# A two-layer attention and feed-forward kernel on one core: two curves moved in front of ScalarE's odd gate activation, and VectorE's first gate product moved two combining steps ahead

## The chip, the cores and the metric

The kernel runs on one core of a Trainium2 chip. The metric is the device time of the launch in microseconds; smaller is better. An execution of the kernel is also profiled, and its trace gives the start and length of each instruction on each engine. TensorE appears there as PE (matmuls) and PEld (weight loads), VectorE as DVE, ScalarE as ACT, GpSimd as POOL, and SyncE's DMA queue as SPq.

## What is computed

Two layers on 512 tokens of width 512. Layer 0 is a quantised product with a context and then a gated feed-forward block whose weights come as 4-bit codes with a scale for each block of 64. Layer 1 is cross-attention (32 heads, 8 key-value heads) and a mixture of 16 routed and one shared expert. The change lies in the feed-forward block of layer 0:

```
def dequant_nf4(q, absmax, shape):
    w = NF4_CODE[q.reshape(-1)]              # 16 values
    w = w.reshape(-1, BLOCK) * absmax[:, None]
    return w.reshape(shape)
...
x = x + _L0_xattn_ref(_layernorm(x), ctx_4096, ...)
# _L0_ffn_ref, on xl = _layernorm(x); M = 1792
g = jnp.einsum('bsh,mh->bsm', xl, Wg)
u = jnp.einsum('bsh,mh->bsm', xl, Wu)
h = jax.nn.silu(g) * u
x = x + jnp.einsum('bsm,hm->bsh', h, Wd)
x = x + _L1_xattn_ref(_layernorm(x), ctx_4096, ...)
x = x + _L1_ffn_ref(_layernorm(x), ...)
```

## The kernel before

Every engine has its program written out by hand, in order, and the programs meet only at semaphores; what stands earlier on an engine runs earlier. The 1792 columns of the feed-forward block are cut into 14 units of 128, taken in 7 pairs: pair i has the even unit 2i and the odd unit 2i + 1. A unit's 1536 weights in each of 128 partitions (gate, up, down) are not looked up in the table: they are a polynomial of the code, built from six curves and six combining steps.

**SyncE** loads the codes of a unit (`load_codes`, L324) and its block scales (`load_absmax`, L331). The codes of unit u wait until four curves of unit u - 1 are issued, in a queue that is also held by the scales.

**ScalarE** computes the curves (`curves`, L504; 128 x 1536, square or absolute value). Their order is a, aa, b, bend, b1, b0. Only "a", "b" and "bend" read the codes. The curves of all units share their buffers, so a curve waits until VectorE has read the curve of the same name of the unit before: "a" waits for combining step 1 of that unit, "aa" for step 2, "b" for 3, "bend" for 4, "b1" for 5. "a" also waits for its codes. ScalarE further computes the gate activation of a unit (`activate_gate`, L509), which waits for TensorE's gate half. Between these it does work of the next layer that was drawn into the pairs: value copies in pair 0 (`ctx_values_hi`, L443), and in pairs 1 to 6 the copies and squares of projected keys (`copy_keys`, L443 and L524), their normalisation (`norm_keys`, L530) and, after TensorE has transposed them, their scaling (`keys_hi`, L536).

**VectorE** does the six combining steps of a unit (`combine_term`, L1186), each in two halves of 128 x 768. Step 1 waits for the "bend" curve, step 2 for "aa", step 3 for "b0". It also computes the gate product (`activate`, L1273: the activated gate times up), which waits for the activation and for TensorE's up half and is inserted between the steps of the next unit; the keys' norms (`key_rms`, L1277 and eight small operations); and the low part of the scaled keys (`keys_lo`, L1288), which waits for ScalarE's scaling.

**TensorE** does for each unit the gate and up matmuls (L808, 16 rows in the trace), which wait for all six combining steps of that unit, and the down projection (L815, 8 rows), which waits for the gate product. Between the two stand, in an even unit, the key projection (L750; values in pair 0), and in an odd one the key transposes (L828):

```
gate_up(2 * i, 0)
project_keys(i - 1, ctx_rows(i - 1))     # pair 0: project_ctx_values(6, 4)
down(2 * i, 0)
gate_up(2 * i + 1, 1)
transpose_keys(i - 1, (KV0, KV1))        # pair 0: project_ctx_values(7, 7)
down(2 * i + 1, 1)
```

Behind pair 6 TensorE goes on with the key projections of the last context tiles, then come layer norm, the attention of eight groups (with GpSimd) and the 20 expert blocks; nothing of that is edited.

Of the kernel before, what the change touches and what calls it, by code (L numbers as in the profile page):

```python
# [49 lines left out]
NC = len(CURVES)  # L50
# [30 lines left out]
def bass_xattn_ffn_two_layers(nc, x, ctx, ctx_t, quant, codes, absmax, wk, wv, wq, wo, norms,  # L81
# [6 lines left out]
    with ctxs:  # L88
# [196 lines left out]
        def accumulator(u):  # L285

            return w0[0] if isinstance(u, int) and u == 0 else acc_buf
# [10 lines left out]
        def ctx_keys(part, z):  # L298
            return lambda h: KTc[part][:, 4 * h:4 * h + 4, bass.ds(z * P, P)]
# [141 lines left out]
        def _(act):  # L441
# [39 lines left out]
            def curves(i, b, which):  # L481

                u = 2 * i + b
                order = FIRST_ORDER if isinstance(u, int) and u == 0 else CURVE_ORDER
                acc = accumulator(u)
                source = {"a": code_buf[b], "b": code_buf[b], "bend": code_buf[b], "aa": a_buf, "b1": acc, "b0": acc}
                target = {"a": a_buf, "b": acc, "bend": bend_buf, "aa": aa_buf, "b1": b1_buf, "b0": acc}

                last_reader = {"a": 1, "aa": 2, "b": 3, "bend": 4, "b1": 5}
                for j in which:  # L490
                    name = order[j]
                    if name == "a":
                        act.wait_ge(codes_loaded[b], 16 * (i + 1))
                    if name in last_reader and (not isinstance(u, int) or u > 0):
                        act.wait_ge(terms_combined, 2 * TERMS * (u - 1) + 2 * last_reader[name])
                    if name == "b" and isinstance(u, int) and u == 1:

                        act.wait_ge(ln_transposed, KD)
                    if name == "aa":
                        act.wait_ge(curves_ready, NC * u + order.index("a") + 1)  # L500
                    if name in ("b1", "b0"):
                        act.wait_ge(curves_ready, NC * u + order.index("b") + 1)
                    f = CURVE_ORDER.index(name)
                    nc.scalar.activation(target[name], source[name], ACT.Abs if name == "bend" else ACT.Square, scale=CURVES[name][0],  # L504
                                         bias=curve_b[:, f:f + 1]).then_inc(curves_ready, 1)

            def activate_gate(u):
                act.wait_ge(gate_done, u + 1)
                nc.scalar.activation(gate_act, GATE, ACT.Silu, scale=NF4_LEAD).then_inc(gate_activated, 1)  # L509
# [6 lines left out]
            def copy_keys(z, buf=0, free=1, banks=(KV0, KV1)):  # L516

                for h in range(2):
                    act.wait_ge(k_projected, 2 * z + h + 1)

                    wait_past(act, k_transposed, 2 * (z + 1 - free))
                    copy(k_raw[buf][:, 4 * h:4 * h + 4, :], banks[h].rearrange("p (a b) -> p a b", a=4), INV, k_copied)
                act.wait_ge(k_copied, 2 * z + 2)
                nc.scalar.activation(k_sq[buf], k_raw[buf], ACT.Square).then_inc(k_squared, 1)  # L524

            def norm_keys(z, buf=0):

                act.wait_ge(k_rstd, z + 1)
                for h in range(KVH):
                    nc.scalar.activation(k_raw[buf][:, h, :], k_raw[buf][:, h, :], ACT.Copy, scale=k_r[buf][:, h:h + 1]).then_inc(k_normed, 1)  # L530

            def keys_hi(z, dst, banks):

                for h in range(2):
                    act.wait_ge(k_transposed, 2 * z + h + 1)
                    nc.scalar.activation(dst(h), banks[h].rearrange("p (a b) -> p a b", a=4), ACT.Copy,  # L536
                                         scale=w_qk[:, 0:1]).then_inc(k_hi, 1)

            def ctx_values_hi(z):
                values_hi(z, ctx_values(0, z), VALUE_BANKS[z])  # L540

            def pair(i, last=False):

                with_keys = not isinstance(i, int) or i > 0
                activate_gate(2 * i)
                if not last:
                    curves(i + 1, 0, range(0, 5 if with_keys else 2))
                if with_keys:
                    copy_keys(i - 1)
                else:  # L550
                    ctx_values_hi(6)
                if not last:
                    curves(i + 1, 0, range(5 if with_keys else 2, NC))
                activate_gate(2 * i + 1)
                if with_keys:
                    norm_keys(i - 1)
                else:
                    ctx_values_hi(7)
                if not last:
                    curves(i + 1, 1, range(0, 2))  # L560
                if with_keys:
                    keys_hi(i - 1, ctx_keys(0, i - 1), (KV0, KV1))
                if not last:
                    curves(i + 1, 1, range(2, NC))

            ctx_values_hi(0)
            act.wait_ge(wk_loaded, 16)
# [534 lines left out]
        def _(dve):  # L1102
# [59 lines left out]
            def combine_term(i, b, d):  # L1162
                u = 2 * i + b
                order = FIRST_ORDER if isinstance(u, int) and u == 0 else CURVE_ORDER
                w, acc = w0[b], accumulator(u)
                o, in0, scalar, in1, op0, op1, curve = (
                    (bend_buf, bend_buf, BEND_FLOOR, a_buf, ALU.max, ALU.add, "bend"),
                    (bend_buf, aa_buf, AA_FLOOR, bend_buf, ALU.max, ALU.add, "aa"),
                    (w, b1_buf, B1_SHIFT, acc, ALU.add, ALU.mult, "b0"),
                    (w, bend_buf, SUM_SHIFT, w, ALU.add, ALU.mult, None),  # L1170
                    (w, b1_buf, B1_FLOOR, w, ALU.max, ALU.add, None),
                    (w, w, LAST_SHIFT, absmax_buf, ALU.add, ALU.mult, None))[d]
                if curve is not None:
                    dve.wait_ge(curves_ready, NC * u + order.index(curve) + 1)
                if d == 2:

                    wait_past(dve, down_done, u - 1)
                if d == TERMS - 1:
                    dve.wait_ge(absmax_loaded, 32 * (u + 1))

                for c in range(2):
                    r = slice(c * HALF, (c + 1) * HALF)

                    if d in (1, 3, 4, 5):
                        dve.wait_ge(terms_combined, 2 * (TERMS * u + d - 1) + c + 1)
                    vec.scalar_tensor_tensor(o[:, r], in0[:, r], scalar, in1[:, r], op0, op1).then_inc(terms_combined, 1)  # L1186
# [13 lines left out]
            def ctx_values_lo(z):  # L1200
                values_lo(z, ctx_values(0, z), ctx_values(1, z), VALUE_BANKS[z])
# [67 lines left out]
            def activate(u, b):  # L1269

                dve.wait_ge(gate_activated, u + 1)
                dve.wait_ge(up_done, u + 1)
                vec.scalar_tensor_tensor(h0[b], UP, NF4_LEAD, gate_act, ALU.mult, ALU.mult).then_inc(h_ready, 1)  # L1273

            def key_rms(z, buf=0):
                dve.wait_ge(k_squared, z + 1)
                n = step.did(vec.tensor_reduce(k_ss[:, :], k_sq[buf], AX, ALU.add))  # L1277
                yield
                step.wait(n)
                n = step.did(vec.tensor_scalar(k_v[:, :], k_ss[:, :], 1.0 / HD, RMS_EPS, ALU.mult, ALU.add))  # L1280
                yield
                step.wait(n)
                yield from rsqrt(k_r[buf][:, :], k_v[:, :], k_t[:, :], k_rstd)
# [7 lines left out]
            def pair(i, last=False):  # L1291
                with_keys = not isinstance(i, int) or i > 0
                for d in range(TERMS):
                    combine_term(i, 1, d)
                    if d == 4:
                        activate(2 * i, 0)
                    if d == 4 and not with_keys:
                        ctx_values_lo(6)
                norm = key_rms(i - 1) if with_keys else iter(())
                for d in range(TERMS):  # L1300
                    if not last:
                        combine_term(i + 1, 0, d)
                    if d == 1:
                        run(norm)
                    if d == 4:
                        activate(2 * i + 1, 1)
                if with_keys:
                    keys_lo(i - 1, ctx_keys(0, i - 1), ctx_keys(1, i - 1), (KV0, KV1))
                else:
                    ctx_values_lo(7)  # L1310
# [346 lines left out]
```

## Time and profile before

| | us |
|---|---|
| median of 3 runs | 977.19 |
| lowest and highest run | 975.2, 981.34 |
| the profiled execution | 980.71 |
| its span, first to last instruction | 978.6 |
| feed-forward block of layer 0, in the span | 63.0 to 274.6 |

The profiled execution's mean granted TensorE clock is 0.982 of full speed. Times in the rows are microseconds from the start of the span. In a timeline a row is a run of like instructions: its start, its length from the first start to the last end, the engine and line, and in brackets how long the engine stood before it and for whom. `xN` counts instructions; one f32 matmul in the code is two of them.

### The profile page before, as it was taken

To read this page: it belongs to the slowest core of one execution; us is meant where nothing else is said; L and a number is where in the kernel's file an instruction comes from. 1 tells how busy PE (TensorE), PEld (TensorE's weight loads), DVE (VectorE), ACT (ScalarE), POOL (GpSimd) and SP (SyncE) were. 2 spreads that over 40 slices of the span, in tenths; PEclk is the share of its full clock that TensorE was granted. 3 is DMA by queue.
4 is the path that set the end of the run, shared out by engine and by line. 5 is a ranking of instruction groups with operands and counts; after the bars stand their busy time and mean duration, and the time that the engine had idled before them with its cause. 6 is when DMAs were issued, how large, how long until landed. Compare 5 with 4: busy or idle time off the path is not lost.

```text
span 978.6 us, 14227 instructions
## 1 busy us (share of the span) xinstructions
PE 898.5 (92%) x4247; PEld 425.5 (43%) x4248; DVE 764.0 (78%) x1366; ACT 636.3 (65%) x936; POOL 220.3 (23%) x147
## 2 busy tenths in 40 slices
PE   2998999999999968899999999999998978999998
PEld 1443444444445423454444445454544434434443
DVE  7998798989675474788788887888888875777776
ACT  6764898788357567777777787777777725333331
POOL 0000000000000015444545445454545520000000
PEclk9999999999999998999999999999999998999999
DMA  8523333432201017887777767876679861222301
GB/s 329 174 79 91 103 102 92 129 97 64 76 0 65 1 24 153 168 160 134 166 143 147 167 128 158 171 156 135 123 146 181 154 193 65 97 97 96 109 20 44
DMA packets 222212, 115.86 MB, mean 118 GB/s; under 512 B 203232, under 2 KB 203232, under 8 KB 222176
## 3 DMA queue, kind: packets, MB, share of 16 engines
q1 hardware_dynamic: 222176, 115.41, 49.8%
q8 instruction: 19, 0.31, 0.1%
q14 instruction: 17, 0.14, 0.0%
HBM read 64.01 MB, written 1.05 MB: 66 GB/s over the span
## 4 chain that ended last, share of the span: by engine, by line
issue 59%; POOL 20%; PE 17%; DVE 2%; ACT 1%; DMA 0%; POOLq 0%; SPq 0%; DVEq 0%; ACTq 0%
POOL arena L437 20%; PE psum L750 17%; ACT arena L443 1%; DMA arena<-wo 0%; DVE arena L1433 0%; DVE arena L1524 0%; POOLq L436 0%; DVE arena L1155 0%; SPq L372 0%; ACT arena L683 0%; DVE arena L1366 0%; DVE row_max L1406 0%; DVE bn L1138 0%; DVE arena L1425 0%; DVE arena L1533 0%
## 5 line engine op out<-in xcount | busy, mean ns | idle before, releaser
L750 PE MATMUL psum<-arena 128*128 128x512 f16 x2640 | 603.7, 382 | 30.6 <-DVE arena L1360 9.5
L750 PEld LDWEIGHTS psum<-arena 128*128 128x128 f16 (+1 forms) x2640 | 255.5, 98 | 345.4 <-issue 50.7
L437 POOL TENSOR_TENSOR arena<-arena 128x768 f16<-128x768 f32 x128 | 218.7, 1709 | 568.5 <-ACT arena L443 568.5
L443 ACT ACTIVATE arena<-arena 128x768 f16<-128x768 f32 (+2 forms) x220 | 193.4, 899 | 101.4 <-DVE arena L1530 72.5
L683 ACT ACTIVATE arena<-psum,neg_max,rq_now 128x768 f32<-128x768 f32 x128 | 126.9, 991 | 86.8 <-DVE neg_max L1415 85.0
L1406 DVE TENSOR_REDUCE row_max<-psum 128x1 f32<-128x768 f32 x128 | 122.1, 954 | 54.8 <-PE psum L975 54.1
L1186 DVE SCALAR_TENSOR_TENSOR arena<-arena 128x768 f32<-128x768 f32 x168 | 148.5, 952 | 12.6 <-ACT arena L504 12.5
L974 PE MATMUL psum<-arena 128*128 (+1 forms) x384 | 134.9, 386 | 3.2 <-ACT arena L683 3.0
L504 ACT ACTIVATE arena<-arena,curve_b 128x1536 f32<-128x1536 int32 (+1 forms) x84 | 127.5, 1566 | 3.4 <-DVE arena L1186 2.7
L443 ACT ACTIVATE arena<-psum 128x512 f16<-128x512 f32 (+3 forms) x126 | 72.2, 585 | 74.7 <-PE psum L750 63.7
L975 PE MATMUL psum<-arena 128*128 (+1 forms) x384 | 106.2, 277 | 0.0
L1433 DVE SCALAR_TENSOR_TENSOR arena<-psum,inv_sum,arena 128x512 f32<-128x512 f32 x128 | 95.4, 745 | 4.6 <-PE psum L750 2.6
L808 PE MATMUL psum<-arena 128*128 128x512 f32 x224 | 98.4, 592 | 0.0
L815 PE MATMUL psum<-arena 128*128 128x512 f32 x112 | 57.9, 666 | 11.3 <-DVE arena L1273 11.3
L808 PEld LDWEIGHTS psum<-arena 128*128 128x128 f32 x224 | 42.6, 190 | 53.2 <-issue 52.4
L1438 DVE SCALAR_TENSOR_TENSOR arena<-arena 128x1536 f16<-128x1536 f32 x20 | 35.1, 1757 | 35.2 <-ACT arena L443 35.2
L974 PEld LDWEIGHTS psum<-arena 128*128 (+1 forms) x384 | 37.9, 99 | 48.0 <-ACT arena L683 5.4
L1524 DVE SCALAR_TENSOR_TENSOR arena<-psum,combine,arena 128x512 f32<-128x512 f32 x80 | 54.3, 743 | 0.0
L975 PEld LDWEIGHTS psum<-arena 128*128 (+1 forms) x384 | 38.0, 99 | 14.4
L815 PEld LDWEIGHTS psum<-arena 128*128 128x128 f32 x112 | 22.9, 210 | 39.0 <-issue 28.7
L1366 DVE SCALAR_TENSOR_TENSOR arena<-arena 128x1024 f16<-128x1024 f32 x16 | 20.2, 1260 | 15.9 <-ACT arena L443 15.9
L1415 DVE TENSOR_SCALAR neg_max<-row_max,rq_now 128x1 f32<-128x1 f32 x128 | 27.4, 214 | 6.4 <-DVE rq_v L1381 1.2
(125 smaller groups left out, 548.9 us busy)
## 6 DMA issues: line engine op xcount, KB each, us to landing
arena<-experts SPq DMA_DIRECT2D x20, 768.0 KB, 4.3
arena<-codes SPq DMA_DIRECT2D x14, 768.0 KB, 5.9
arena<-absmax SPq DMA_DIRECT2D x28, 384.0 KB, 5.0
arena<-wq SPq DMA_DIRECT2D x8, 1024.0 KB, 6.2
arena<-wo SPq DMA_DIRECT2D x16, 512.0 KB, 4.6
arena<-ctx_t SPq DMA_DIRECT2D x2, 1024.0 KB, 10.7
arena<-wv SPq DMA_DIRECT2D x2, 1024.0 KB, 12.7
arena<-ctx SPq DMA_DIRECT2D x2, 1024.0 KB, 15.0
```

The source lines that it names most:

```text
L437: pool.tensor_tensor(lo, probs[n % 2], hi, ALU.subtract).then_inc(probs_split, 1)
L443: nc.scalar.activation(o, i, ACT.Copy, scale=scale).then_inc(done, 1)
L504: nc.scalar.activation(target[name], source[name], ACT.Abs if name == "bend" else ACT.Square, scale=CURVES[name][0], bias=curve_b[:, f:f + ...
L683: nc.scalar.activation(probs[n % 2], SCORE[n % 2], ACT.Exp, scale=rq_now[:, h * TT + s:h * TT + s + 1], bias=neg_max[:, n % 4:n % 4 + 1], ...
L750: m = nc.tensor.matmul(o, lhs(a, k), rhs(b, k), start=first and n == 0, stop=last and n == total - 1)
L808: m = nc.tensor.matmul(o, w0[b][:, c + k * P:c + (k + 1) * P], xnT32[:, k, :], start=k == 0, stop=k == KD - 1)
L815: m = nc.tensor.matmul(DOWN[t], h0[b][:, t * P:(t + 1) * P], w0[b][:, 2 * D:3 * D], start=first, stop=True, skip_group_check=True)
L974: nc.tensor.matmul(o[:, 0:CTX], q, key_head(KTc[kb], g, b * CTX, CTX), start=p == 0, stop=p == parts - 1)
L975: m = nc.tensor.matmul(o[:, CTX:KEYS], q, key_head(KTl[kb], g, b * (KEYS - CTX), KEYS - CTX), start=p == 0, stop=p == parts - 1)
L1186: vec.scalar_tensor_tensor(o[:, r], in0[:, r], scalar, in1[:, r], op0, op1).then_inc(terms_combined, 1)
L1406: return step.did(vec.tensor_reduce(row_max[:, c], SCORE[n % 2], AX, ALU.max))
L1433: vec.scalar_tensor_tensor(x_res[:, s, :], PROJ[h % 2], inv_sum[:, c:c + 1], x_res[:, s, :], ALU.mult, ALU.add)\
```

## The change

ScalarE: in `pair`, the first two curves ("a", "aa") of the odd unit of the next pair stand in front of the odd gate activation instead of behind the key normalisation (behind the value copies in pair 0); the next two ("b", "bend") take their place, and the last two stay behind the key scaling. VectorE: in `pair(0)` alone, the gate product of unit 0 stands behind combining step 3 of unit 1 instead of behind step 5.

```
                 if not last:
                     curves(i + 1, 0, range(5 if with_keys else 2, NC))
+                    curves(i + 1, 1, range(0, 2))
                 activate_gate(2 * i + 1)
                 if with_keys:
                     norm_keys(i - 1)
                 else:
                     ctx_values_hi(7)
                 if not last:
-                    curves(i + 1, 1, range(0, 2))
+                    curves(i + 1, 1, range(2, 4))
                 if with_keys:
                     keys_hi(i - 1, ctx_keys(0, i - 1), (KV0, KV1))
                 if not last:
-                    curves(i + 1, 1, range(2, NC))
+                    curves(i + 1, 1, range(4, NC))
...
                 for d in range(TERMS):
                     combine_term(i, 1, d)
-                    if d == 4:
+                    if d == (4 if with_keys else 2):
                         activate(2 * i, 0)
```

On VectorE in pair 0, before, from the first combining step of unit 1: ten halves, the product, the value remainders, and then the last step of unit 1 with five steps of unit 2.

```order
L1186 SCALAR_TENSOR_TENSOR arena<-arena 128x768 x10
L1273 SCALAR_TENSOR_TENSOR arena<-psum,arena 128x512
L1198 SCALAR_TENSOR_TENSOR arena<-psum,arena 128x512 x2
L1186 SCALAR_TENSOR_TENSOR arena<-arena 128x768 x12
L1273 SCALAR_TENSOR_TENSOR arena<-psum,arena 128x512
```

The same place now (lines are one further on):

```order
L1187 SCALAR_TENSOR_TENSOR arena<-arena 128x768 x6
L1274 SCALAR_TENSOR_TENSOR arena<-psum,arena 128x512
L1187 SCALAR_TENSOR_TENSOR arena<-arena 128x768 x4
L1199 SCALAR_TENSOR_TENSOR arena<-psum,arena 128x512 x2
L1187 SCALAR_TENSOR_TENSOR arena<-arena 128x768 x12
L1274 SCALAR_TENSOR_TENSOR arena<-psum,arena 128x512
```

The product (L1273, now L1274) stands behind six halves instead of ten; the last step of unit 1 has the same instructions ahead of it as before.

On ScalarE from the last four curves of unit 2 in pair 0 to the normalisation of keys in pair 1, before: L504 are curves, L509 gate activations, L443 and L524 copies and squares, L530 key normalisation, L536 key scaling.

```order
L504 ACTIVATE arena<-arena,curve_b 128x1536 x4
L509 ACTIVATE arena<-psum 128x512
L443 ACTIVATE arena<-psum 128x512 x2
L504 ACTIVATE arena<-arena,curve_b 128x1536 x6
L509 ACTIVATE arena<-psum 128x512
L504 ACTIVATE arena<-arena,curve_b 128x1536 x5
L443 ACTIVATE arena<-psum 128x512 x2
L524 ACTIVATE arena<-arena 128x1024
L504 ACTIVATE arena<-arena,curve_b 128x1536
L509 ACTIVATE arena<-psum 128x512
L530 ACTIVATE arena<-arena,k_r 128x128 x8
L504 ACTIVATE arena<-arena,curve_b 128x1536 x2
```

The same place now:

```order
L504 ACTIVATE arena<-arena,curve_b 128x1536 x6
L509 ACTIVATE arena<-psum 128x512
L443 ACTIVATE arena<-psum 128x512 x2
L504 ACTIVATE arena<-arena,curve_b 128x1536 x4
L509 ACTIVATE arena<-psum 128x512
L504 ACTIVATE arena<-arena,curve_b 128x1536 x5
L443 ACTIVATE arena<-psum 128x512 x2
L524 ACTIVATE arena<-arena 128x1024
L504 ACTIVATE arena<-arena,curve_b 128x1536 x3
L509 ACTIVATE arena<-psum 128x512
L530 ACTIVATE arena<-arena,k_r 128x128 x8
L504 ACTIVATE arena<-arena,curve_b 128x1536 x2
```

Two curves have come in front of each odd activation (the first and the third L509 here), and two fewer stand behind it. The numbers of instructions are the same; TensorE's, GpSimd's and SyncE's programs are unchanged.

## Rows read from the trace of the kernel before

**Rows 1.** The page's groups: halves of VectorE, curves of ScalarE (busy us, mean ns | idle before).

```profile
L1186 DVE SCALAR_TENSOR_TENSOR arena<-arena 128x768 f32<-128x768 f32 x168 | 148.5, 952 | 12.6 <-ACT arena L504 12.5
...
L504 ACT ACTIVATE arena<-arena,curve_b 128x1536 f32<-128x1536 int32 (+1 forms) x84 | 127.5, 1566 | 3.4 <-DVE arena L1186 2.7
```

**Rows 2.** Windows by pair, 0 to 3 and 6: length, busy us of each engine, granted clock.

```profile
63.00:99.70 36.70, 32.98 (x98) 14.40 (x97) 30.34 (x38) 19.89 (x18) 0.00 (x0) 0.95 0.37 105
99.70:131.80 32.10, 29.07 (x81) 12.74 (x80) 27.47 (x40) 29.34 (x32) 0.00 (x0) 0.95 0.31 91
131.80:158.70 26.90, 26.90 (x81) 12.31 (x80) 24.68 (x37) 20.91 (x26) 0.00 (x0) 1.00 0.35 101
158.70:189.80 31.10, 28.75 (x82) 12.84 (x81) 28.24 (x41) 28.40 (x31) 0.00 (x0) 0.95 0.41 116
...
247.70:274.60 26.90, 26.90 (x81) 12.23 (x80) 14.43 (x25) 8.43 (x16) 0.00 (x0) 1.00 0.16 48
```

**Rows 3.** Waits from 63.0 to 274.6 us: total, times, longest.

```profile
ACT arena L509 <- PE psum L808: 32.4, 10, 6.1
...
DVE arena L1186 <- ACT arena L504: 12.5, 8, 5.4
PE psum L815 <- DVE arena L1273: 11.3, 5, 3.7
```

**Rows 4.** Timeline of pair 0 and the start of pair 1.

```profile
69.50 8.77 DVE L1186 SCALAR_TENSOR_TENSOR arena<-arena 128x768 f32<-128x768 f32 x10
...
69.96 5.34 PE L750 MATMUL psum<-arena 128*128 128x512 f16 x24
...
78.19 0.69 DVE L1273 SCALAR_TENSOR_TENSOR arena<-psum,arena 128x512 f32<-128x512 f32 x1
...
79.02 5.37 PE L815 MATMUL psum<-arena 128*128 128x512 f32 x8 [3.72 <-DVE arena L1273]
...
79.99 10.51 DVE L1186 SCALAR_TENSOR_TENSOR arena<-arena 128x768 f32<-128x768 f32 x12
...
84.23 7.03 PE L808 MATMUL psum<-arena 128*128 128x512 f32 x16
...
91.09 5.34 PE L750 MATMUL psum<-arena 128*128 128x512 f16 x24
...
96.27 3.60 PE L815 MATMUL psum<-arena 128*128 128x512 f32 x8
...
96.97 9.10 ACT L504 ACTIVATE arena<-arena,curve_b 128x1536 f32<-128x1536 int32 x6
...
103.17 8.78 DVE L1186 SCALAR_TENSOR_TENSOR arena<-arena 128x768 f32<-128x768 f32 x10 [5.37 <-ACT arena L504]
```

**Rows 5.** Timeline of pair 1: the two down projections and the odd product.

```profile
112.60 3.70 PE L815 MATMUL psum<-arena 128*128 128x512 f32 x8 [0.68 <-DVE arena L1273]
...
125.83 0.68 DVE L1273 SCALAR_TENSOR_TENSOR arena<-psum,arena 128x512 f32<-128x512 f32 x1
...
126.57 5.40 PE L815 MATMUL psum<-arena 128*128 128x512 f32 x8 [2.18 <-DVE arena L1273]
```

**Rows 6.** Timeline from the odd product of pair 2 to that of pair 3.

```profile
154.42 0.69 DVE L1273 SCALAR_TENSOR_TENSOR arena<-psum,arena 128x512 f32<-128x512 f32 x1 [0.29 <-PE psum L808]
...
155.17 3.70 PE L815 MATMUL psum<-arena 128*128 128x512 f32 x8
...
157.78 1.41 DVE L1288 SCALAR_TENSOR_TENSOR arena<-psum,w_qk,arena 128x512 f32 x2 [0.93 <-ACT arena L536]
...
161.03 8.78 DVE L1186 SCALAR_TENSOR_TENSOR arena<-arena 128x768 f32<-128x768 f32 x10 [1.84 <-ACT arena L504]
...
183.80 0.68 DVE L1273 SCALAR_TENSOR_TENSOR arena<-psum,arena 128x512 f32<-128x512 f32 x1
```

**Rows 7.** Window behind the gap of pair 1: TensorE busy first, granted clock third from the end.

```profile
126.50:130.00 3.50, 3.43 (x5) 1.62 (x6) 3.07 (x5) 3.50 (x4) 0.00 (x0) 0.59 0.04 12
```

**Rows 8.** The page's DMA issues: codes, KB each, us to landing.

```profile
arena<-codes SPq DMA_DIRECT2D x14, 768.0 KB, 5.9
```

More of the change, by code:

```diff
@@ L553, in pair @@
                     curves(i + 1, 0, range(5 if with_keys else 2, NC))
+                    curves(i + 1, 1, range(0, 2))
                 activate_gate(2 * i + 1)
@@ L559, in pair @@
                 if not last:
-                    curves(i + 1, 1, range(0, 2))
+                    curves(i + 1, 1, range(2, 4))
                 if with_keys:
@@ L563, in pair @@
                 if not last:
-                    curves(i + 1, 1, range(2, NC))
+                    curves(i + 1, 1, range(4, NC))
             ctx_values_hi(0)
@@ L1294, in pair @@
                     combine_term(i, 1, d)
-                    if d == 4:
+                    if d == (4 if with_keys else 2):
                         activate(2 * i, 0)
```

## The prediction, made before the changed kernel was run

> **What bounds the kernel now.** I read the page's groups first. VectorE's combining halves (L1186, 952 ns each) and ScalarE's curves (L504, 1566 ns) are the costly groups that the change touches, and VectorE stood 12.5 us in front of the halves, for the curves [rows 1]. All of this lies in the first feed-forward layer, so next come the windows cut at the start of each of its seven pairs, 63.0 to 274.6 us [rows 2]. The reader is to see two kinds of pair. Pairs 2, 4 and 6 take 26.90 us, TensorE busy throughout at granted clock 1.00 (2 and 6 are shown). Pairs 1, 3 and 5 take 32.1, 31.1 and 31.0 us, at 0.94 to 0.95 (1 and 3 are shown). Pair 0 is longer, with other work in it. The waits of this stretch name the cause [rows 3]: TensorE stands 11.3 us in 5 places, each in front of a down projection (L815), for VectorE's gate product (L1273). VectorE's 12.5 us for curves lie wholly here, and ScalarE stands 32.4 us in front of its gate activations (L509), for TensorE. So ScalarE waits with curves still to do, and VectorE later waits for those curves. The gaps cost more than their length: after 2.18 us of standing, eight matmuls of the down projection took 5.40 us [rows 5] instead of 3.60 [rows 4], and the granted clock of that stretch is 0.59 [rows 7], which is a part at 1.2 GHz among 2.4. I call the 1.8 us a half-rate tail. The 3.72 us gap of pair 0 has one too (5.37 us) [rows 4]; the 0.68 us gap of pair 1 has none (3.70 us) [rows 5].
>
> **The change, second edit (VectorE, pair 0).** No instruction is added; the product of unit 0 changes places with four of the ten combining halves in front of it. Ten halves took 8.77 us and one takes 0.95 [rows 1, 4], so one is issued every (8.77 - 0.95) / 9 = 0.87 us. The six that stay in front start at 69.50, so the product starts at 74.7 instead of 78.19 and ends at 75.4. TensorE is busy until 69.96 + 5.34 = 75.3, so the down projection starts at 75.5 instead of 79.02 [rows 4]: 3.5 us earlier, without a tail, 3.44 us long (96.27 to 99.7 [rows 2, 4]). But what follows it, the gate and up matmuls of unit 1 (L808), needs the last combining step of unit 1, and that is not moved: the same instructions stand in front of it. It ends at 79.99 + 0.87 + 0.95 = 81.8 as before; 84.23 can become 81.95, no earlier. The wait moves: TensorE is free at 79.0 and stands 3.0 us there. That gap lies between 2.18 and 3.72 us, which both had a tail, so I charge 1.8 us: the next product starts at 81.95 + 6.86 + 1.8 = 90.6, against 91.09 (6.86 is 84.23 to 91.09). This edit is worth 0.5 us, or 2.3 if the gap has no tail. Pair 0 ends at 99.2 instead of 99.7.
>
> **First edit (ScalarE).** Again nothing is added: two of the twelve curves of a pair move in front of the odd activation, where ScalarE was standing. They wait for the first two combining steps of the next even unit, which VectorE does early in the second half of a pair; their codes are loaded long before (third rival). In pair 0 they find the longest standing, 6.1 us [rows 3]. Behind the last value copy only four curves are left instead of six, and the one that VectorE waits for ("bend") is the second, not the fourth. From 96.97 six curves take 9.10, so they are issued every (9.10 - 1.57) / 5 = 1.51 us: the fourth ends at 103.07, and VectorE starts at 103.17 [rows 1, 4]. Now VectorE starts two curves (3.0) and pair 0's 0.5 us earlier: at 99.7. From there VectorE ran without standing to the odd product at 125.83, 22.66 us later [rows 4, 5]; so the product starts at 122.3, and the down projection, 0.74 us behind it [rows 5], at 123.0. TensorE gets there by its own pace 155.17 - 131.8 = 23.4 us after the pair's start [rows 2, 6], at 122.6. It stands 0.4 us instead of 2.18 and 0.68 (the even product of the pair, 3.5 us earlier, is no longer waited for). At 0.4 us I charge no tail. Pair 2 starts 3.53 us later (155.17 to 158.7), at 126.6 instead of 131.8.
>
> From pair 2 on each engine is taken at its own pace. TensorE: 26.90 us a pair. VectorE: from one odd product to the next 183.80 - 154.42 = 29.38, in which it stood 0.93 us for the scaled keys (L536) and 1.84 for curves [rows 6], so 26.61 of work. The 1.84 goes, because two of the curves are already done. The 0.93 stays: the scaled keys still stand behind two curves, only other ones. With 0 to 0.93 of it VectorE needs 26.6 to 27.5 us, against TensorE's 26.90. Taken at 0.45, it is 0.15 us too slow in each of pairs 2 to 5, 0.6 us in all (0 to 2.5). So the two engines are nearly even, and the slow pairs vanish: the layer ends at 126.6 + 5 x 26.90 + 0.6 = 261.7 instead of 274.6. **Sum: 12.9 us** = 0.5 (pair 0) + 4.7 (pair 1) + 4.2 and 4.1 (pairs 3 and 5 down to 26.90) - 0.6. Of it 5.4 are three half-rate tails that are no longer paid. Behind the layer nothing is edited, and TensorE goes on directly with key projections, so the rest shifts as a whole.
>
> The profiled execution took 980.71 us for a span of 978.6; the sum makes that 967.8. The median of the runs shown is 977.19, 3.5 us below it, the size of two tails; should the median execution pay fewer tails than the profiled one, it has less to win. I don't know that, and take 12.0 instead of 12.9 from the median: **965.2 us**. Ends: 15.3 us (no tail in pair 0, VectorE never late) gives 961.9; 11.0 us (VectorE 0.63 late in each of four pairs) gives 966.2; with the 3.5 us less for tails as well it is 969.7.
>
> **Rivals.** (1) *The clock falls in the small gaps as well.* Gaps of 0.2 to 0.5 us remain in front of the odd down projections, behind short transposes. If three of them have a tail, 5.4 us come back: 965.2 + 5.4 = 970.6. Against it: the 0.68 us gap of pair 1 with its 3.70 us [rows 5]. The Trainium skill speaks for it: TensorE: Matmul & The Clock Gate, section "A second HAM failure mode: psum-queue depth-cycling", says that small idles between groups of matmuls, frequent enough, make the clock go to and fro between its two states. By that rule the result is this rival's; by the row it is the forecast.
>
> (2) *The wait for curves turns into a wait for scaled keys.* If these come 2.5 us or more behind VectorE, instead of 0.93, its pair is 29.1 us again, as the mean of 26.9 and 31.1 is now; only pair 0 and pair 1 are won, about 5 us: 972. Against it: the curves in front of them wait for combining steps 3 and 4 of a unit whose fifth VectorE has done by then.
>
> (3) *Slower: the odd activation is held by a load.* The first moved curve waits for its codes, and behind it on ScalarE's queue stand the activation, the normed keys that TensorE transposes, and the scaled keys. The codes of unit 5 are requested when unit 3's "bend" is done, at 99.6, and land 5.9 us later [rows 8]; the curve's turn comes near 115 (pair 1 starts at 99.2, its gate half is done at 102.8, then come six curves and the key copies), and it could start near 118 without making the product at 122.3 late. So it decides only from some 19 us of landing. At 25 us each of five pairs would pay 6 us and a tail, 34.7 us in place of a mean of 29.0: 28 us slower, 1005. The Trainium skill, Perfetto Trace Analysis, section "Tensor Engine Instruction (MATMUL, LD_WEIGHTS)", states that ScalarE and VectorE are strictly first in, first out; so the activation can't pass the curve. The trace agrees: ScalarE stood 32.4 us in front of activations [rows 3], with curves behind them that it could have done.
>
> (4) *The gap of pair 0 has no tail:* 1.8 us more, 963.4.
>
> **How the numbers follow.** Forecast 0.70 (own range 962 to 968), rival 4 0.14, rival 1 0.08, rival 2 0.05, rival 3 0.03. The range 960.5 to 971.5 takes in the forecast with its ends, rival 4 and rival 1; rivals 2 and 3 and what I haven't thought of lie outside. 1% is 9.8 us, about what a measurement of this kernel can tell from no change, so 967.4 is the border. Nine tenths of the forecast (0.63) and rival 4 (0.14) lie below it: 0.77 faster. The rest of the forecast, rival 1 and rival 2 make 0.20 within 1%; rival 3 is the 0.03 slower.
>
> **What would show it.** In the windows by pair: all of pairs 2 to 6 near 27 us at clock 1.00, no alternation. In the waits: VectorE on L504 from 12.5 to under 4 us, TensorE on the gate product from 11.3 to under 2, and a new wait near 3 us of TensorE for combining steps, near 79 us, with matmuls at half rate behind it. ScalarE's standing in front of odd activations under 1 us. Wrong it would be if pairs of 31 us remain, if matmuls at half rate follow gaps under 1 us, or if the stages behind the layer don't keep their length.

## The result, and the profile after

The changed kernel takes 961.96 us (median of 4 runs, 961.18 to 963.82) where the kernel before takes 977.87 beside it (4 runs, 975.2 to 981.34): 15.9 us, or 1.6%, between the medians. The ratio on record, which isn't the quotient of the medians, is 0.9847, and its interval, 0.9819 to 0.9875, lies below 0.99 as a whole. The forecast was 965.2. The profiled execution took 961.18 us for a span of 959.0, at a mean granted clock of 0.990 (before: 980.71, 978.6, 0.982). All rows of the changed kernel stand one line further on: L1187 are the combining halves, L1274 the gate product, L809 the gate and up matmuls, L816 the down projection.

The page's groups that answer to [rows 1] (busy us, mean ns | idle before, and what ended it): the instructions cost what they cost, and VectorE's standing for curves fell from 12.5 to 2.2 us.

```profile
L1187 DVE SCALAR_TENSOR_TENSOR arena<-arena 128x768 f32<-128x768 f32 x168 | 148.4, 952 | 2.3 <-ACT arena L504 2.2
...
L504 ACT ACTIVATE arena<-arena,curve_b 128x1536 f32<-128x1536 int32 (+1 forms) x84 | 127.8, 1566 | 5.2 <-DVE arena L1187 4.4
```

The windows by pair of the changed kernel, pairs 0 to 3 and 6 (length, busy us of each engine, granted clock third from the end), answer to [rows 2]. The alternation is gone: pairs of 27.3 and 26.9 us, all at clock 1.00. The layer runs from 63.07 to 259.99 us in the span, 196.92 instead of 211.55.

```profile
63.10:97.40 34.30, 31.41 (x97) 13.63 (x96) 30.17 (x38) 23.10 (x20) 0.00 (x0) 1.00 0.40 111
97.40:124.70 27.30, 26.95 (x81) 12.32 (x80) 26.48 (x39) 26.09 (x29) 0.00 (x0) 1.00 0.31 92
124.70:151.60 26.90, 26.90 (x81) 12.32 (x80) 25.66 (x38) 24.25 (x28) 0.00 (x0) 1.00 0.41 118
151.60:178.90 27.30, 26.93 (x82) 12.33 (x81) 26.59 (x40) 25.02 (x28) 0.00 (x0) 1.00 0.40 115
...
233.10:260.00 26.90, 26.90 (x82) 12.23 (x81) 15.78 (x26) 8.79 (x17) 0.00 (x0) 1.00 0.22 64
```

The waits from 63.1 to 260.0 us (total, times, longest) answer to [rows 3]. TensorE's 11.3 us for gate products are 1.3 now, ScalarE's 32.4 us before its activations are 17.3. A wait of 2.6 us is new: TensorE stands once for a combining step. And VectorE waits 2.9 us in 6 times for scaled keys (L536).

```profile
ACT arena L509 <- PE psum L809: 17.3, 12, 5.2
...
DVE arena L1289 <- ACT arena L536: 2.9, 6, 0.8
PE psum L809 <- DVE arena L1187: 2.6, 1, 2.6
...
DVE arena L1187 <- ACT arena L504: 2.2, 1, 2.2
PE psum L816 <- DVE arena L1274: 1.3, 4, 0.4
```

The timeline of pairs 0 and 1 (start, length, engine and line, in brackets the standing before it) answers to [rows 4, 5]:

```profile
74.70 0.68 DVE L1274 SCALAR_TENSOR_TENSOR arena<-psum,arena 128x512 f32<-128x512 f32 x1
...
75.53 3.67 PE L816 MATMUL psum<-arena 128*128 128x512 f32 x8 [0.25 <-DVE arena L1274]
...
79.97 10.51 DVE L1187 SCALAR_TENSOR_TENSOR arena<-arena 128x768 f32<-128x768 f32 x12
...
81.84 7.13 PE L809 MATMUL psum<-arena 128*128 128x512 f32 x16 [2.65 <-DVE arena L1187]
...
83.62 3.25 ACT L504 ACTIVATE arena<-arena,curve_b 128x1536 f32<-128x1536 int32 x2 [1.69 <-DVE arena L1187]
...
86.78 0.58 ACT L509 ACTIVATE arena<-psum 128x512 f32<-128x512 f32 x1
...
94.69 5.96 ACT L504 ACTIVATE arena<-arena,curve_b 128x1536 f32<-128x1536 int32 x4
...
97.75 8.78 DVE L1187 SCALAR_TENSOR_TENSOR arena<-arena 128x768 f32<-128x768 f32 x10 [2.23 <-ACT arena L504]
...
116.54 0.60 ACT L509 ACTIVATE arena<-psum 128x512 f32<-128x512 f32 x1 [0.58 <-PE psum L809]
...
120.42 0.69 DVE L1274 SCALAR_TENSOR_TENSOR arena<-psum,arena 128x512 f32<-128x512 f32 x1
...
121.16 3.70 PE L816 MATMUL psum<-arena 128*128 128x512 f32 x8 [0.35 <-DVE arena L1274]
```

Read from the top: the first product at 74.70 lets the down projection start 3.49 us earlier. Its wait comes back in front of unit 1's gate and up matmuls (81.84, 2.65 us). The two moved curves (83.62) lie where ScalarE stood. They fill a little more than that: the first waited 1.69 us for VectorE's combining step, so the activation behind them (86.78) is 1.08 us earlier than before (87.86), while TensorE's gate and up matmuls start 2.39 us earlier. The other 1.3 us the activation is held by the curves. Then four curves instead of six follow the value copies, VectorE starts unit 3 at 97.75 instead of 103.17, and TensorE stands 0.35 us instead of 2.18 in front of the odd down projection, with no matmul at half rate behind it (3.70 us).

The timeline from pair 2 to pair 3 answers to [rows 6]: VectorE waits 0.78 us for scaled keys, then goes on with combining halves without the 1.84 us for curves, and TensorE stands 0.37 us in front of the next odd down projection.

```profile
150.53 1.41 DVE L1289 SCALAR_TENSOR_TENSOR arena<-psum,w_qk,arena 128x512 f32 x2 [0.78 <-ACT arena L536]
...
151.85 8.77 DVE L1187 SCALAR_TENSOR_TENSOR arena<-arena 128x768 f32<-128x768 f32 x10
...
175.36 3.70 PE L816 MATMUL psum<-arena 128*128 128x512 f32 x8 [0.37 <-DVE arena L1274]
```

So the layer is 14.6 us shorter: 2.25 in pair 0, 4.83 in pair 1, and 3.77 and 3.78 in pairs 3 and 5. The span, though, is 19.6 us shorter. The other 5 us lie behind the layer, in one place: the stretch from the first to the 13th softmax exponential of the attention, which took 43.35 us before and 38.11 after. The experiments show whether that belongs to the change.

### The profile page after: what moved, and what is told of

It is laid out like the page before. It is cut to its first block, busy times and chain, and to the rows that moved or that the text cites. A ratio compares the mean times of both kernels' runs of the same rounds, so it can differ in the third digit from the quotient of the medians.

```text
span 959.0 us, 14228 instructions
## 1 busy us (share of the span) xinstructions
PE 887.4 (93%) x4248; PEld 422.0 (44%) x4248; DVE 764.8 (80%) x1366; ACT 636.8 (66%) x936; POOL 220.2 (23%) x147
## 4 chain that ended last, share of the span: by engine, by line
issue 58%; POOL 21%; PE 17%; DVE 2%; ACT 1%; DMA 1%; POOLq 0%; SPq 0%; DVEq 0%; ACTq 0%
POOL arena L437 21%; PE psum L751 17%; ACT arena L443 1%; DMA arena<-wo 1%; DVE arena L1434 0%; DVE arena L1525 0%; POOLq L436 0%; DVE arena L1156 0%; SPq L372 0%; ACT arena L684 0%; DVE arena L1367 0%; DVE row_max L1407 0%; DVE bn L1139 0%; DVE arena L1426 0%; DVE arena L1534 0%
## 5 line engine op out<-in xcount | busy, mean ns | idle before, releaser
L443 ACT ACTIVATE arena<-arena 128x768 f16<-128x768 f32 (+2 forms) x220 | 193.4, 898 | 100.7 <-DVE arena L1531 72.5
L1187 DVE SCALAR_TENSOR_TENSOR arena<-arena 128x768 f32<-128x768 f32 x168 | 148.4, 952 | 2.3 <-ACT arena L504 2.2
L504 ACT ACTIVATE arena<-arena,curve_b 128x1536 f32<-128x1536 int32 (+1 forms) x84 | 127.8, 1566 | 5.2 <-DVE arena L1187 4.4
L443 ACT ACTIVATE arena<-psum 128x512 f16<-128x512 f32 (+3 forms) x126 | 72.6, 585 | 73.6 <-PE psum L751 62.5
L809 PE MATMUL psum<-arena 128*128 128x512 f32 x224 | 98.5, 593 | 2.6 <-DVE arena L1187 2.6
L809 PEld LDWEIGHTS psum<-arena 128*128 128x128 f32 x224 | 42.5, 190 | 56.2 <-issue 51.9
L816 PE MATMUL psum<-arena 128*128 128x512 f32 x112 | 51.0, 598 | 1.3 <-DVE arena L1274 1.3
L816 PEld LDWEIGHTS psum<-arena 128*128 128x128 f32 x112 | 20.7, 190 | 24.3 <-issue 20.1
## 6 DMA issues: line engine op xcount, KB each, us to landing
arena<-wv SPq DMA_DIRECT2D x2, 1024.0 KB, 12.8
```

The costliest lines, as they stand in the source:

```text
L443: nc.scalar.activation(o, i, ACT.Copy, scale=scale).then_inc(done, 1)
L809: m = nc.tensor.matmul(o, w0[b][:, c + k * P:c + (k + 1) * P], xnT32[:, k, :], start=k == 0, stop=k == KD - 1)
L816: m = nc.tensor.matmul(DOWN[t], h0[b][:, t * P:(t + 1) * P], w0[b][:, 2 * D:3 * D], start=first, stop=True, skip_group_check=True)
```

## The experiments

Theory: the two curves give the bulk (VectorE is no longer held by them), the product only moves a wait, and a part of the gain is matmuls that no longer run at 1.2 GHz. The rivals: the product gives much of it; or the whole 19.6 us belong to the change, the attention's part too. Edits are against the changed kernel unless said. "Layer" is the layer's length in the profiled execution, 196.92 above. The versions with one run are read by their layer and its rows; a single time shows little by itself.

| | median us (runs) | ratio to before, interval | layer us |
|---|---|---|---|
| curves only | 966.21 (5) | 0.9905, 0.9872 to 0.9938 | 199.2 |
| product only | 977.03 (10) | 0.9999, 0.9979 to 1.0019 | 210.95 |
| before again | 976.32 (10) | 0.9999, 0.997 to 1.0029 | 207.84 |
| after again | 963.97 (4) | 0.9863, 0.9823 to 0.9903 | 198.64 |
| four curves | 980.18 (1) | before beside it 976.28 | 214.64 |
| pair 0's curves as before | 969.04 (1) | the same | 203.11 |
| values later | 963.69 (1) | the same | 195.72 |
| keys earlier | 963.98 (1) | the same | 197.82 |
| values later, keys earlier | 960.03 (6) | 0.9824, 0.9801 to 0.9847 | 194.94 |
| after, third | 963.19 (6) | 0.9855, 0.9831 to 0.9879 | 196.90 |

**Curves only** (the product as before the change):

```diff
-                    if d == (4 if with_keys else 2):
+                    if d == 4:
```

> The first edit alone (the two curves moved, VectorE's first product left behind combining step 5). Theory (the curves were the cause of the slow pairs, the product only moves a wait): pair 0 stays as before the change, 36.6 us with a gap near 3.7 us in front of its first down projection and matmuls at 1.2 GHz behind it; VectorE starts unit 3 3.0 us earlier than before the change, pairs 1 to 6 take 26.9 to 27.5 us, the layer ends near 262.2 instead of 274.6, and the time is about 2.3 us above the changed kernel's: 964 to 965. Rival (the slow pairs go only if VectorE also starts earlier by the product's move): pairs of 31 us remain, time 969 or more.

Windows of its pairs 0 to 3:

```profile
63.30:99.90 36.60, 32.88 (x97) 14.31 (x96) 30.34 (x38) 23.14 (x20) 0.00 (x0) 0.95 0.37 106
99.90:127.20 27.30, 26.95 (x82) 12.32 (x80) 26.45 (x39) 26.11 (x29) 0.00 (x0) 1.00 0.31 91
127.20:154.10 26.90, 26.90 (x82) 12.33 (x80) 25.65 (x38) 24.29 (x28) 0.00 (x0) 1.00 0.39 115
154.10:181.40 27.30, 26.91 (x81) 12.33 (x80) 26.59 (x40) 25.06 (x28) 0.00 (x0) 1.00 0.40 119
```

Pair 0 is as long as before (36.6 us at clock 0.95, [rows 2]); pairs 1 to 3 are those of the full change. The layer ends at 262.51 us and is 12.4 us shorter: the curves alone make all that pairs 1 to 6 gain. The layer was forecast well (its end near 262.2), the time was not: 966.21 us lies above the 964 to 965 expected.

**Product only** (against the kernel before):

```diff
-                    if d == 4:
+                    if d == (4 if with_keys else 2):
```

> The second edit alone (product behind combining step 3 in pair 0, curves as before the change). Theory: the wait moves to the gate and up matmuls of unit 1, which start at 81.8; if the matmuls behind that gap run at 2.4 GHz as in the changed kernel's profile, pair 0 ends at 97.4 instead of 99.7 and the layer is 2.3 us shorter; if part of them runs at 1.2 GHz, 0.5 us shorter. The slow pairs 1, 3 and 5 stay at 31 to 32 us. Time 975.5 to 977.5. Rival (most of the gain is the product's): layer over 6 us shorter, time under 972.

TensorE's timeline in pair 0, and the window of the matmuls behind its new gap:

```profile
75.60 3.67 PE L815 MATMUL psum<-arena 128*128 128x512 f32 x8 [0.24 <-DVE arena L1273]
...
81.91 8.80 PE L808 MATMUL psum<-arena 128*128 128x512 f32 x16 [2.64 <-DVE arena L1186]
```

```profile
81.90:90.70 8.80, 8.79 (x17) 3.80 (x18) 8.64 (x10) 0.69 (x2) 0.00 (x0) 0.81 0.61 179
```

The gap is the one of the changed kernel (2.64 us), but here the 16 matmuls took 8.80 us instead of 7.13, at a granted clock of 0.81, which is a part at 1.2 GHz among 2.4, as in [rows 7]. Pair 0 is 0.6 us shorter, and the time doesn't move: the product by itself moves a wait.

**Before again, after again** (both unchanged, on one chip with the two above):

> The kernel before, unchanged, with a second profile. Question: do the 5 us that the changed kernel's profile also gained behind the layer, between the first and the thirteenth softmax exponential of the attention, belong to the change? Theory (they are the spread of single executions: the profiled execution before had more matmuls at 1.2 GHz there): this profile need not show the 43.35 us from the first to the thirteenth exponential again, and the layer is 211.6 us long again within 1 us, with four gaps followed by matmuls at 1.2 GHz. Rival (the change brings them): 43.35 us again within 0.5.

> The changed kernel, unchanged, with a second profile. Layer 196.9 us again within 0.5. Question: is the absence of matmuls at 1.2 GHz behind the 2.65 us gap of pair 0 fixed or by chance? Fixed: the gate and up matmuls of unit 1 take 7.13 us again. By chance: they may take up to 8.8 us, and the layer is up to 1.8 us longer. From the first to the thirteenth exponential of the attention: 38.1 us if that is the changed kernel's own, otherwise anything from 38 to 43.4.

TensorE's down projections in the kernel before, of this execution:

```profile
79.08 6.68 PE L815 MATMUL psum<-arena 128*128 128x512 f32 x8 [3.72 <-DVE arena L1273]
...
127.95 3.70 PE L815 MATMUL psum<-arena 128*128 128x512 f32 x8 [2.17 <-DVE arena L1273]
...
184.25 3.70 PE L815 MATMUL psum<-arena 128*128 128x512 f32 x8 [1.99 <-DVE arena L1273]
```

This is the miss that teaches most. I expected a layer of 211.6 us again, with matmuls at half rate behind each large gap. The gaps are there, 2.17 instead of 2.18 us in pair 1 [rows 5], but only the first has slow matmuls behind it; the three others took 3.70 us instead of 5.40, and the layer is 207.84 us. Its pairs 2 to 5 take 27.38, 28.91, 27.39 and 28.92, a mean of 28.15 where the first profile had 28.98. So the slow matmuls are no fixed cost of a gap: the same code has them in one execution and not in the next. The changed kernel varies too. After its 2.64 us gap the matmuls now took:

```profile
81.88 8.83 PE L809 MATMUL psum<-arena 128*128 128x512 f32 x16 [2.64 <-DVE arena L1187]
```

These profiles also answer for the 5 us behind the layer. The windows from the first to the 13th exponential, of before, after, before again and after again, in this order:

```profile
355.50:398.85 43.35, 34.73 (x174) 15.84 (x173) 25.19 (x51) 29.42 (x48) 19.71 (x12) 0.88 0.67 137
```

```profile
341.03:379.14 38.11, 30.98 (x167) 14.37 (x166) 26.67 (x51) 29.43 (x49) 19.74 (x12) 0.93 0.76 152
```

```profile
352.06:391.81 39.75, 30.18 (x167) 14.42 (x168) 26.58 (x51) 29.49 (x49) 19.73 (x12) 0.96 0.74 145
```

```profile
342.80:382.81 40.01, 33.46 (x173) 15.37 (x172) 25.91 (x51) 29.50 (x49) 19.73 (x12) 0.89 0.73 148
```

The kernel before needs 43.35 in one execution and 39.75 in another, the changed one 38.11 and 40.01, and the other profiles 39.7 to 41.8. The first pair of profiles happens to stand at the two ends of this spread, which is luck. So nothing shows this part of the 19.6 us to belong to the change: the unchanged kernel moves by 3.6 us there by itself.

**Four curves** in front of the odd activation, none between the normalisation and the scaling:

```diff
-                    curves(i + 1, 1, range(0, 2))
+                    curves(i + 1, 1, range(0, 4))
...
-                if not last:
-                    curves(i + 1, 1, range(2, 4))
```

> Four curves instead of two in front of the odd activation (a, aa, b, bend; none left between the key normalisation and the key scaling). Theory (two curves fit where ScalarE stood; what stands in front of the activation holds it and all behind it, in order): bend waits for combining step 4 of the even unit, so the odd activation comes 3 to 4 us later than in the changed kernel (pair 1: near 120.3 instead of 116.54), the key transposes wait for the normalisation behind it, the odd down projections start 2.5 to 4 us later in pairs 1 to 5, and TensorE has gaps in front of the transposes: pairs of 29.5 to 32.5 us, layer 210 to 222 us, time 974 to 990. Rival (VectorE is late anyway, so the activation has room for all four): layer within 2 us of the changed kernel's 196.9 to 198.6.

The timeline of its pair 1 (lines two less than in the changed kernel):

```profile
119.75 1.57 ACT L504 ACTIVATE arena<-arena,curve_b 128x1536 f32<-128x1536 int32 x1 [0.16 <-DVE arena L1185]
...
121.24 0.58 ACT L509 ACTIVATE arena<-psum 128x512 f32<-128x512 f32 x1
...
121.71 2.43 ACT L530 ACTIVATE arena<-arena,k_r 128x128 f32<-128x128 f32 x8
...
124.29 1.06 PE L827 MATMUL psum<-ident,arena 128*128 128x128 f32 x8 [2.54 <-ACT arena L530]
```

The window of that pair, and TensorE's wait for the normed keys in the whole layer:

```profile
99.20:128.60 29.40, 26.86 (x81) 12.19 (x80) 26.10 (x38) 24.61 (x28) 0.00 (x0) 1.00 0.35 99
```

```profile
PE psum L827 <- ACT arena L530: 12.8, 5, 2.6
```

The activation comes at 121.24 instead of 116.54. Of these 4.7 us, 1.8 are not the curves': pair 1 begins that much later here (99.2 instead of 97.4), as the matmuls behind the gap of pair 0 took 8.83 us. Counted from the pair's start, the activation is 2.9 us later, about the 3.0 that two more curves take. With it come the normed keys: TensorE stands 12.8 us in 5 places, now for these (L530), before the transposes. The layer is 16.0 us longer than in the execution with two curves that has the same slow matmuls in pair 0 ("after again"), and 3.1 to 6.8 longer than in the two of the kernel before. This is the ordering that the slower rival rested on, set off by hand: the activation stands behind a curve in ScalarE's queue and waits for it.

**Pair 0's curves as before the change**, all other pairs changed:

```diff
-                    curves(i + 1, 1, range(0, 2))
+                    curves(i + 1, 1, range(0, 2 if with_keys else 0))
...
-                    curves(i + 1, 1, range(2, 4))
+                    curves(i + 1, 1, range(2 if with_keys else 0, 4))
```

> The changed kernel, but in pair 0 the curves stay behind the odd activation; pairs 1 to 5 have the two curves in front. Theory (the two engines are nearly even, so a late start of VectorE is paid once, by pair 1, and not again): VectorE starts unit 3 3.0 us later than in the changed kernel, pair 1 takes 30.3 us, or 32 with matmuls at 1.2 GHz behind its gap, pairs 2 to 6 stay at 26.9 to 27.4; layer 3.0 to 4.9 us longer than the changed kernel's, time 965 to 969. Rival (the gain of pairs 3 and 5 rests on the head start that VectorE gets in pair 0): pairs of 29 to 31 us stay after pair 1, layer 205 or more.

Its windows of pairs 1 and 2:

```profile
100.50:130.90 30.40, 27.38 (x81) 12.16 (x80) 26.63 (x39) 30.18 (x32) 0.00 (x0) 1.00 0.28 81
130.90:157.80 26.90, 26.90 (x81) 12.32 (x80) 25.48 (x38) 22.93 (x27) 0.00 (x0) 1.00 0.42 118
```

VectorE's start on unit 3:

```profile
103.96 8.78 DVE L1187 SCALAR_TENSOR_TENSOR arena<-arena 128x768 f32<-128x768 f32 x10 [5.37 <-ACT arena L504]
```

VectorE starts unit 3 after 5.37 us of standing, as before the change [rows 4], and pair 1 takes 30.40 us; from pair 2 on all is as in the changed kernel. So VectorE's late start is a debt of one place, paid once in pair 1, and pairs 3 and 5 owe their 31 us to the curves of their own neighbours. The layer is 6.2 us longer than 196.92, where 3.0 to 4.9 was expected: the slow matmuls came in pair 0, behind the 2.65 us gap (10.20 us for the 16, pair 0 37.43 us), and not behind the 1.81 us gap of pair 1, where I had allowed for them.

**Values later**: the value remainders behind unit 1's last combining step, not in front of it.

```diff
-                    if d == 4 and not with_keys:
+                    if d == 5 and not with_keys:
                         ctx_values_lo(6)
```

> The changed kernel, with VectorE's two value remainders of pair 0 (1.2 us) moved behind the last combining step of unit 1. Theory (after the change the last combining step sets the start of unit 1's gate and up matmuls, not the product): they start 1.2 us earlier, at 80.6 instead of 81.84, after a gap of 1.4 us; pair 0 takes 33.2 us instead of 34.4 without matmuls at 1.2 GHz behind the gap, and the layer is 1.2 us shorter, 195.7 (by up to 1.8 more where the other kernel had such matmuls). Rival (something else holds these matmuls): they start at 81.8 again.

TensorE's timeline in pair 0:

```profile
80.85 7.13 PE L809 MATMUL psum<-arena 128*128 128x512 f32 x16 [1.44 <-DVE arena L1187]
```

The gap shrinks from 2.65 to 1.44 us and the start of unit 1 moves from 81.84 to 80.85, which is 1.20 us earlier counted from the layer's start (63.07 and 63.28): it is VectorE's last combining step that sets it, as the prediction had it. The layer is 1.2 us shorter.

**Keys earlier**: one curve fewer in front of the key scaling.

```diff
-                    curves(i + 1, 1, range(2, 4))
+                    curves(i + 1, 1, range(2, 3))
...
-                    curves(i + 1, 1, range(4, NC))
+                    curves(i + 1, 1, range(3, NC))
```

> The changed kernel, with the key scaling one curve earlier: behind b instead of behind bend. Theory (what VectorE still waits for, 2.5 us in five pairs, is the key scaling, and it makes the odd products 0.35 us late in pairs 3 and 5): VectorE's waits for the key scaling fall under 0.5 us in all, the gaps in front of the odd down projections of pairs 3 and 5 go, these pairs take 26.9 us; layer 0.7 us shorter, 196.2 (198.0 with matmuls at 1.2 GHz in pair 0). Rival (the wait turns into one for the bend curve, which now stands behind the scaling): VectorE waits as long for curves, and the layer is as long as before.

Its waits over the layer:

```profile
PE psum L816 <- DVE arena L1274: 0.6, 2, 0.3
...
DVE arena L1289 <- ACT arena L536: 0.4, 1, 0.4
```

VectorE's wait for scaled keys falls from 2.9 to 0.4 us, and pairs 2 to 6 are all 26.90 us: the 0.4 us that pairs 3 and 5 still had over TensorE's own pace was this wait. (The layer is longer than the 196.92 above only by pair 0, whose matmuls behind the gap took 8.83 us.)

**Values later and keys earlier**, timed beside the changed kernel on one chip:

> The changed kernel with both further moves: key scaling one curve earlier and the value remainders behind the last combining step of unit 1. Theory (the two savings lie at different places on TensorE's path and add): pair 0 33.2 us, pairs 2 to 6 26.9, layer 195.0 without matmuls at 1.2 GHz behind the gap of 1.4 us; 1.9 us less than the changed kernel, or 3.6 less than an execution of it that has such matmuls; time 959 to 962. Rival (they don't add, because the earlier start of unit 1 finds VectorE late again): layer 195.7 or more.

> The changed kernel beside the version with both further moves, on the same chip. Layer 196.9 us, or 198.6 with matmuls at 1.2 GHz behind the gap of pair 0; time 961 to 965.

The two edits together take 960.03 us against 963.19: 3.2 us between the medians, 2.0 us between the layers (194.94 and 196.90). The intervals of the two ratios overlap, so that this version beats the changed kernel is likely and not shown by the times; that it beats the kernel before is shown.

## Why the prediction came out as it did

*The moved wait.* Right in place and cause: the down projection started at 75.53 (75.5 forecast), and unit 1's gate and up matmuls at 81.84 (81.95), held by the last combining step, as "values later" shows by moving it. The gap was 2.65 us instead of 3.0, mostly because the down projection in front of it took 3.67 us and not 3.44.

*The half-rate tail behind it, 1.8 us.* Wrong for the profiled execution, which was rival 4's: 7.13 us for the 16 matmuls, no tail, and edit 2 worth 2.25 us instead of 0.5. The step that failed is the reason given for the charge, that gaps of 2.18 and 3.72 us had a tail and so one between them would: it took one execution for a rule. As a size it was good: in five of the seven profiles that have this gap the tail is there, 1.7 us in four and 3.1 in the fifth. (1.7 is the size in the first profile too: a down projection behind the transposes takes 3.70 us at full speed [rows 6], so 5.40 is 1.7 more, and the three tails of the sum are 5.1 us, not 5.4.) With 1.7 ("after again") the layer is 198.64, and 211.55 - 198.64 = 12.9 is the sum of the prediction.

*Two curves, pair 1.* Right. VectorE started at 97.75; the 99.7 forecast, less the tail not paid and the shorter gap, is 97.6. The odd product came 22.67 us later (22.66), the gap was 0.35 us (0.4) without a tail, and the pair won 4.83 us (4.7). "Curves only" shows that these alone make it.

*Pairs 2 to 6.* Right in cause and near in size: 26.90 and 27.3, with 0.8 us left over TensorE's pace where 0.6 was charged, spread otherwise: 0.4 each in pairs 3 and 5 and nothing in the others. VectorE waited 2.9 us in 6 times for scaled keys; the mean of 0.48, where 0.45 was taken, hides waits of 0.17 to 0.78, and the 0.78 us stand just ahead of the two pairs with a gap. "Keys earlier" shows the cause. Rival 2's 2.5 us did not come near.

*Rival 1, the clock in small gaps.* It did not occur: the down projections behind gaps of 0.24 to 0.69 us take 3.67 or 3.70 us in every profile here, so none has slow matmuls. The Trainium skill, TensorE: Matmul & The Clock Gate, section "A second HAM failure mode: psum-queue depth-cycling", states that frequent small idles between groups of matmuls make the clock go to and fro. These traces show no such thing, with 0.35 to 0.37 us of standing once in each of pairs 1, 3 and 5 and a granted clock of 1.00 there; for this kernel the measurement decides.

*Rival 3, the held activation.* The load never came late; the moved curve stood 1.69 us in pair 0, for VectorE and not for its codes. The ordering that the rival rested on is real, as "four curves" shows; what a late load would cost was not tried.

*What failed in the step to the time.* The prediction took its sum against the profiled execution, saw that this was 3.5 us above the median, put the surplus down to tails that the median execution would not pay, and so took 12.0 us instead of 12.9 off the median. The medians gave 15.9, 13.8 and 14.0, so the discount went the wrong way, as did the tail that the profiled execution didn't pay. The 961.96 measured is 3.2 us below the forecast. It lies in the range of 960.5 to 971.5, just under the 962 at which the forecast's own range began, and on the side of rival 4. That the profiled execution was the one without the tail is chance: five of the seven with this gap had it. Only half of the surplus was where I put it: of the 6.9 us between the spans of the two profiles of the kernel before, 3.7 lie in the layer and 3.6 in the beginning of the attention, a stretch that I had not looked at (the rest gives 0.4 back). And "three tails that are no longer paid" treated as fixed what varies: "before again" paid none in pairs 1, 3 and 5, and a larger one in pair 0 (6.68 us instead of 3.67, so 3.0). Its pairs 1 to 5 took 143.0 us; those of the changed kernel take 135.6. So 7.4 us of the gain there are standing taken away, and up to 5.0 more (148.0 less 143.0) are tails, in executions that have them. The prediction's sign of being wrong, that stages behind the layer don't keep their length, did appear (43.35 and 38.11 us at the attention's start); the second profiles show it to be no sign of that, as the unchanged kernel doesn't keep it either.

*Still open.* By the profiles the layer gains between 9.2 (207.84 - 198.64) and 14.6 us, and the medians stand at the upper end of that or above it. The three gaps of pairs 1, 3 and 5 had their tails in the first profile and in that of "product only", and not in "before again"; how often the median execution pays them can't be told from three profiles. The mean granted clock that the record lists for each run says a little more. The four runs of the kernel before at 0.989 to 0.991 took 974.2 us on average, and the eleven of the changed kernel at the same clocks 962.9: 11 us are gained at the same clock. Of 42 runs of the kernel before, the middle one stands at 0.985, so some 3 of the 14 us go with the clock. In which stretch the median execution loses it, these numbers don't say, so how the 14 us divide by place is not settled.

## What to carry to other kernels

Where an engine stands in one place and its own output is waited for in another, look for work on its queue that already could run, and move just as much as the standing holds: two curves took 8.6 to 12.4 us off this layer, by which profile of the kernel before one takes, and four made it 3.1 to 6.8 us longer than before, since they outlasted the standing and held the activation behind them by 2.9 us. Before pricing a wait that is removed, ask what the waiting engine needs next: the product moved ahead by 3.5 us gave 0.6 us in one execution and 2.25 in another, as the next matmuls waited for something that had not moved. And take two profiles of the kernel before where a term is a chance event (a clock that fell, a stretch that differs): one can't show which of its rows come back, and where the runs list their granted clock, runs at the same clock can be compared.

## What the runs showed of the hardware

Whether matmuls run at 1.2 GHz behind a gap of TensorE varied between executions of the same code. Behind 2.64 or 2.65 us there were none in two profiles (7.13 us for the 16) and some in five (8.80 to 10.20 us, at a granted clock of 0.81 to 0.70). The three gaps of 1.99 to 2.35 us in pairs 1, 3 and 5 had them all in two profiles (before, product only) and not one in a third (before again). Behind 1.44, 1.45 and 1.81 us none had them, and behind 3.72 us all three profiles with that gap did, for 1.7 us (before, curves only) or 3.0 (before again). It varied within one execution too: of the five gaps of 2.54 to 2.56 us with four curves, three were followed by slow transposes (1.95 to 1.97 us for the eight) and two were not (1.06 and 1.10). The Trainium skill, TensorE: Matmul & The Clock Gate, section "What's actually happening", states that the point of the switch varies from run to run, since what watches the engine runs freely; the 7.13 and 8.83 us in one kernel agree in that they vary. Why they do, no run here shows.

The beginning of the attention, untouched by any edit, took 38.11 to 43.35 us, with granted clocks of 0.88 to 0.96 in the four windows shown: a spread of 5.2 us, a third of the 15.9 that the change moved.
